# Attention scores and unmasked maxima of the own items' prefix groups as products over each head's own 64 rows

## The chip, the cores and the metric

The kernel runs on one Trainium2 chip, on 8 cores at once. Each core runs the same program on its own data: core 2b works for batch entry b on its first 512 positions, core 2b + 1 on its last 512. The metric is the device time of the slowest core in microseconds (us), and the median over runs is given. The engines of a core are called PE (matmul), PEld (weight load, beside PE), DVE (vector), ACT (scalar), POOL (GpSimd) and SP (DMA queue).

## The reference, cut to what matters

Layer 0 is a causal attention of 16 heads of 16 features in 4 key groups, beside a binarized linear layer; layer 1 is a gated cumulative mean and a gated MLP. The change touches the attention alone:

```python
q = _apply_rope(q, cos, sin)                       # 16 heads
k = jnp.repeat(_apply_rope(k, cos, sin), G, axis=1)  # 4 key groups, each for G = 4 heads
scores = jnp.einsum('bhqd,bhkd->bhqk', q, k)
scores = jnp.where(causal[None, None, :, :], -jnp.inf, scores)
attn = jax.nn.softmax(scores / sqrt(D), axis=-1)
out = jnp.einsum('bhqk,bhkd->bhqd', attn, v)
```

## The kernel before

**Data.** A core holds 1024 positions: the first 512 of its batch entry (the prefix) and its own 512. Each head's queries are split in pieces and stacked as 48 rows plus a shift row, in a half of 64 rows. `kept_qs` holds two heads for each pair, one in rows 0 to 63 and one in rows 64 to 127. `kept_ks[:, half, g]` holds the keys of key group g in the rows of one half, and zeros in the rows of the other half. A product over all 128 rows therefore adds zeros for the half that isn't meant.

**Items and groups.** The stage of phase_a2 works through eight items (key group, column half), in the order of `ITEMS`: (0,0), (1,0), (0,1), (1,1), (2,1), (3,1), (2,0), (3,0). Counted from 0, items 2 to 5 are the own items: 512 own queries against 8 key tiles of 128. Their key tiles j = 0 to 3 belong to the prefix and have no causal diagonal (the prefix groups); j = 4 to 7 lie on it. For each item n and key tile j there is a group of four scores S0 to S3, one for each head (i = 0 to 3); head i uses half i % 2 of the rows, so S0 and S2 use the lower, S1 and S3 the upper half.

**PE's order in a group.** PE's program is written out in code order. Score i waits until ACT has taken the exponential of the score three before (three PSUM banks in turn). Behind the score of i = 2 PE issues `weigh` of the group two before (here W): four products of 128 rows by 32 columns, each to its own 32 output partitions, in two passes each, so eight records. Behind the scores stand the units of the row maxima that `PLACED` puts there, for the next item. A unit is two products, one for each half, into two PSUM banks, and DVE reduces it (L723). Two sets of two banks are used in turn, so a unit waits until DVE has reduced the unit two before. A unit whose columns hold the causal diagonal (here D) also gets two products of 128 columns with a mask (L712); a unit without one (here U) is two products of 512 columns.

In items 2, 3 and 4 the prefix groups have this order on PE:

- j = 0 and 1: S0, S1, D, S2, W, U, S3
- j = 2 and 3: S0, D, S1, S2, W, U, S3

In item 5 there is no U in the prefix groups; j = 0 to 2 are S0, D, S1, S2, W, S3, and j = 3 is S0, S1, D, S2, W, S3. The units of the prefix groups are called U1 to U4 and D1 to D4 below, by the group j = 0 to 3 in which they stand.

**Other engines.** ACT takes the exponentials (L1159 in the prefix groups). DVE reduces the units and, behind the unit of (j, i) = (1, 1), turns and normalises the item before (L1296, L1304, L1308, L1315 for odd key groups). POOL splits a layer-1 weight in the first group or groups of an own item (L1113 and L1115, `SPLIT_AT`). The score products are at L1231, those of the units at L708, `weigh` at L1214. L400, L429 are products of an earlier stage, phase_a1: L429 is `stack`, products over 32 rows, whose four head pieces lie in four bands of 32 rows.

Of the kernel before, what the change touches and what calls it, by code (L numbers as in the profile page):

```python
# [26 lines left out]
P = 128  # L27
# [6 lines left out]
CW = 512  # L34
NC = S // CW
OWN = NC - 1
TC = CW // P
# [7 lines left out]
HALF = P // 2  # L45
# [624 lines left out]
ITEMS = [(0, 0), (1, 0), (0, 1), (1, 1), (2, 1), (3, 1), (2, 0), (3, 0)]  # L670
# [26 lines left out]
def unit_scores(ps, bank, u):  # L697

    return ps[:, bank:bank + 2, 0:u[3]]


def unit_products(nc, kept, scores, n, u):

    qs, ks, identb, future = (kept[m] for m in ("qs", "ks", "identb", "future"))
    g, (qt, pair, k0, width) = ITEMS[n][0], u
    diagonal = k0 + width == (qt + 1) * P
    for half in range(2):
        mm_ = nc.tensor.matmul(scores[:, half, :], qs[:, 2 * g + pair, qt * P:qt * P + P],  # L708
                               ks[:, half, g, k0:k0 + width], start=True, stop=not diagonal)
    if diagonal:  # L710
        for half in range(2):
            mm_ = nc.tensor.matmul(scores[:, half, width - P:width], identb[:, :], future[:, :],  # L712
                                   start=False, stop=True)
    return mm_
# [321 lines left out]
def phase_a2(nc, w_qkv, w_swiglu, packed, kept, early):  # L1036
    with ExitStack() as ctx:
# [3 lines left out]
        def sem(name):  # L1041
            return ctx.enter_context(nc.semaphore("t_" + name))

        ident, woh, wol, qs, ks, vv, x1, mx, mm = (kept[n] for n in
            ("ident", "woh", "wol", "qs", "ks", "vv", "x1", "mx", "mm"))
# [7 lines left out]
        ps = kept["ps"]  # L1053
# [3 lines left out]
        unit_ready, unit_done = sem("unit_ready"), sem("unit_done")  # L1057
# [7 lines left out]
        def unit_bank(unit):  # L1065

            return 2 * (unit % 2)

        def slot_uses(unit):

            return max(v + 1 for v in range(-1, unit) if v < 0 or unit_bank(v) == unit_bank(unit))

        def score_bank(u):
            return BANKS_S[u % len(BANKS_S)]

        class Count:
            unit = 0
# [3 lines left out]
        @block.sync  # L1081
        def _(sp):
            def load_early(i):
                which, k, first, n = EARLY[i]
                w = (w_qkv, w_swiglu)[which]
                if i >= STAGES:
                    sp.wait_ge(stage_lo, i - STAGES + 1)
                sp.dma_start(stage[:, i % STAGES, 0:n], w[k * P:k * P + P, first:first + n]).then_inc(stage_in[i % STAGES], 16)

            for i in range(STAGES):  # L1090
                load_early(i)
            for n, (g, c) in enumerate(ITEMS):
                if n:
                    sp.wait_ge(mt_done, n)
                    load_shift(nc, kept, n, mt[:, n % 2, :], shift_in[n % 2])
                if n in LOAD_AT:
                    load_early(LOAD_AT[n])
                if n == LOAD_SLICES_AT:

                    sp.wait_ge(stage_lo, len(EARLY))  # L1100
                    for i in range(2):
                        load_slice(sp, early, packed, i)
            for i in range(2, EARLY_LOADS):
                load_slice(sp, early, packed, i)
# [63 lines left out]
        @block.tensor  # L1168
        def _(pe):
            count = Count()  # L1170

            def max_unit(n, qt, pair, k0, width):
                g, c = ITEMS[n]
                if slot_uses(count.unit):
                    pe.wait_ge(unit_done, slot_uses(count.unit))
                scores = unit_scores(ps, unit_bank(count.unit), (qt, pair, k0, width))
                unit_products(nc, kept, scores, n, (qt, pair, k0, width)).then_inc(unit_ready, 1)
                count.unit += 1

            def out_unit(h):  # L1180

                if h == 0:
                    pe.wait_ge(al_done, OWN_PAIRS)
                pe.wait_ge(unit_done, count.unit - 1)
                for i in range(2):
                    r = slice((2 * h + i) * P, (2 * h + i + 1) * P)
                    for k in range(KE):
                        mm_ = three(nc, ps[:, 2 * (count.unit % 2) + i, 0:E], ah[OWN][:, k, r], al[OWN][:, k, r],
                                    woh[:, k, :], wol[:, k, :], k == 0, k == KE - 1)
                mm_.then_inc(unit_ready, 1)  # L1190
                count.unit += 1

            def max_rows(n):

                bank = score_bank(rows_block(n - 1))
                pe.wait_ge(exp_done, rows_block(n - 1) - len(BANKS_S) + 1)
                pe.wait_ge(mm_done, n)
                for t in range(TC):
                    mm_ = nc.tensor.transpose(ps[0:G, bank, t * P:t * P + P], mm[:, n % 2, t, :], ident[:, :])
                mm_.then_inc(mt_ready, 1)  # L1200

            def weigh(k):
                n, j = group_at(k)
                g, c = ITEMS[n]
                kt, off, diagonal = key_tiles(n)[j]
                if j == 0 and n:

                    pe.wait_ge(norm, (n - 1) * NORM + 1)
                if diagonal:
                    pe.wait_ge(causal_done, diagonals_upto(k))  # L1210
                else:
                    pe.wait_ge(exp_done, (k + 1) * G)
                for i in range(G):
                    mm_ = nc.tensor.matmul(ps[32 * i:32 * i + 32, BANK_O, off:CW], vv[:, g, kt, :],  # L1214
                                           pr[:, k % P_SLOTS, i, off:CW],
                                           start=(j == 0), stop=(j == len(key_tiles(n)) - 1))
                mm_.then_inc(pv_done, 1)

            for n, (g, c) in enumerate(ITEMS):
                if n:  # L1220
                    pe.wait_ge(shift_in[n % 2], (n + 1) // 2 * 32)
                for j, (kt, off, diagonal) in enumerate(key_tiles(n)):
                    k = groups_before(n) + j
                    for i in range(G):
                        u = G * k + i
                        if u == rows_block(n) and n + 1 < NI:
                            pe.wait_ge(mt_done, n + 1)
                        elif u >= len(BANKS_S):
                            pe.wait_ge(exp_done, u - len(BANKS_S) + 1)
                        if u >= FIRST_SCORES:  # L1230
                            nc.tensor.matmul(ps[:, score_bank(u), off:CW], ks[:, i % 2, g, kt * P:kt * P + P],  # L1231
                                             qs[:, 2 * g + i // 2, c * CW + off:c * CW + CW],
                                             start=True, stop=True).then_inc(score_ready, 1)
                        if u + 1 == rows_block(n) and n + 1 < NI:
                            max_rows(n + 1)
                        if i == 2 and k >= LAG:
                            weigh(k - LAG)
                        for m, unit in PLACED.get((n, j, i), ()):
                            max_unit(m, *unit)
                        if (n, j, i) in OWN_OUT_AT:  # L1240
                            out_unit(OWN_OUT_AT[n, j, i])
            turn_rows(nc, pe, early, TURN_F, columns, lambda t, k: early["xn"][:, t, k, :], ident)
            for k in range(GROUPS - LAG, GROUPS):
                weigh(k)


            pe.wait_ge(early["x_hi_done"], KE)
            for i in range(2):
                wait_slice(pe, early, i)
                hi, lo = early["ring"][i]  # L1250
                for k in range(KE):
                    nc.tensor.matmul(first_ug[:, i, :], hi[:, k, 0:P], early["xfh"][:, k, :], start=k == 0, stop=False)
                    nc.tensor.matmul(first_ug[:, i, :], lo[:, k, 0:P], early["xfh"][:, k, :], start=False, stop=False)
            pe.wait_ge(early["x_lo_done"], KE)
            for i in range(2):
                for k in range(KE):
                    mm_ = nc.tensor.matmul(first_ug[:, i, :], early["ring"][i][0][:, k, 0:P], early["xfl"][:, k, :],
                                           start=False, stop=k == KE - 1)
            mm_.then_inc(early["ug_ready"], 1)
# [632 lines left out]
```

## Time and profile before

| | us |
|---|---|
| median of 3 runs | 354.26 (354.25 to 354.32) |
| the profiled execution | 355.02 |
| its span, first to last instruction, slowest core | 353.3 |
| span of the eight cores | 350.9 to 353.3 |
| PE busy | 318.6 (90%) |
| DVE busy | 245.0 (69%) |
| ACT busy | 178.4 (50%) |
| POOL busy | 110.7 (31%) |

The profile is of one execution, on the slowest of its cores, core 4. Its time lies 1.7 us above its span and 0.8 us above the median of the runs. A matmul's end is modelled, so consecutive matmuls overlap in the records by their latency; what a product costs on PE is read from start to start.

### The profile page before, as it was taken

What the parts mean: (1) busy time and instruction counts of PE and PEld (TensorE: products, weight loads), DVE (VectorE), ACT (ScalarE), POOL (GpSimd) and SP (SyncE); (2) the same over time, 40 slices, a digit from 0 to 9 for tenths busy, and PEclk for the clock granted to TensorE, in tenths of its full rate; (3) what the DMA queues carried; (4) which work ended last, traced back from release to release, by engine and by line L of the source; (5) the groups of instructions that cost most, each with busy time, mean ns of one, the idle gap of its engine ahead of it and who ended that gap; (6) DMA issues with size and microseconds to landing.
All of it is one profiled execution on the core that took longest, in us unless ns stands there. A gap on an engine that the chain in (4) does not pass through costs nothing. (4 is left out here: it accounts for less than half of the span.)

```text
span 353.3 us, 4729 instructions; the slowest of 8 cores (350.9 to 353.3 us)
## 1 busy us (share of the span) xinstructions
PE 318.6 (90%) x1782; PEld 221.2 (63%) x1782; DVE 245.0 (69%) x335; ACT 178.4 (50%) x324; POOL 110.7 (31%) x109
## 2 busy tenths in 40 slices
PE   0878987699999999899998888799999999999995
PEld 0664766465645645445444356688877886788885
DVE  6599967778896785973549466997757899921113
ACT  2447550155577675756966452445269921253221
POOL 7044210011432502713312643338022023065330
PEclk9996999989999999989999698989999999999999
DMA  6800000500000102002210400124132220010001
GB/s 152 267 5 2 1 0 3 147 5 0 2 2 15 47 0 62 1 1 62 69 52 0 118 4 0 39 82 108 30 103 52 57 71 0 0 43 18 0 2 59
DMA packets 10510, 14.86 MB, mean 42 GB/s; under 512 B 2388, under 2 KB 5720, under 8 KB 10488
## 3 DMA queue, kind: packets, MB, share of 16 engines
q1 hardware_dynamic: 10488, 14.57, 15.2%
q8 instruction: 14, 0.23, 0.3%
q14 instruction: 8, 0.07, 0.1%
HBM read 13.97 MB, written 0.52 MB: 41 GB/s over the span
## 5 line engine op out<-in xcount | busy, mean ns | idle before, releaser
L723 DVE TENSOR_REDUCE kept_mx<-kept_ps 128x2 f32<-128x1024 f32 x64 | 62.8, 1019 | 18.5 <-PE kept_ps L708 17.1
L1162 ACT ACTIVATE t_pr<-kept_ps 128x512 f32<-128x512 f32 (+3 forms) x128 | 49.5, 438 | 46.4 <-PE kept_ps L1231 39.9
L1231 PE MATMUL kept_ps<-kept_qs,kept_ks 128*128 128x512 f32 (+3 forms) x189 | 62.2, 398 | 2.3 <-ACT t_pr L1162 1.1
L708 PE MATMUL kept_ps<-kept_ks,kept_qs 128*128 128x512 f32 (+3 forms) x192 | 55.5, 373 | 8.1 <-DVE kept_mx L723 4.8
L1126 POOL TENSOR_SCALAR_AFFINE_SELECT t_pr<-t_pr 128x512 f32<-128x512 f32 x32 | 21.8, 682 | 99.2 <-ACT t_pr L1162 99.2
L1231 PEld LDWEIGHTS kept_ps<-kept_qs,kept_ks 128*128 128x128 f32 x189 | 34.8, 198 | 25.9 <-ACT t_pr L1162 14.9
L708 PEld LDWEIGHTS kept_ps<-kept_ks,kept_qs 128*128 128x128 f32 x192 | 32.3, 194 | 28.5 <-DVE kept_mx L723 17.8
L1159 ACT ACTIVATE t_pr<-kept_ps,kept_prefix 128x512 f32<-128x512 f32 x64 | 39.3, 690 | 13.1 <-PE kept_ps L1231 12.7
L1214 PE MATMUL kept_ps<-t_pr,kept_vv 128*32 128x512 f32 (+3 forms) x384 | 43.1, 526 | 0.9 <-DVE t_ot L1296 0.9
L1709 DVE TENSOR_TENSOR b_gg<-kept_ps,b_gg 128x512 f32<-128x512 f32 x24 | 16.3, 680 | 36.2 <-ACT b_gg L1512 36.1
L723 DVE TENSOR_REDUCE kept_mm<-kept_ps 128x2 f32<-128x256 f32 (+3 forms) x32 | 25.9, 821 | 21.4 <-PE kept_ps L712 21.4
L1512 ACT ACTIVATE b_gg<-kept_ps 128x512 f32<-128x512 f32 x24 | 14.3, 595 | 35.8 <-PE kept_ps L57 35.8
L1664 PE MATMUL kept_ps<-b_down,b_gg 128*128 128x256 f32 x128 | 30.2, 379 | 0.0
L1664 PEld LDWEIGHTS kept_ps<-b_down,b_gg 128*128 128x128 f32 x128 | 24.2, 189 | 4.2 <-issue 0.5
L55 PE MATMUL kept_ps<-kept_ks,kept_qs 128*128 128x512 f32 x60 | 25.5, 424 | 1.0 <-DVE b_gg L1709 0.5
L57 PE MATMUL kept_ps<-kept_ks,kept_qs 128*128 128x512 f32 x60 | 23.5, 392 | 0.0
L56 PE MATMUL kept_ps<-kept_ks,kept_qs 128*128 128x512 f32 x60 | 23.4, 390 | 0.0
L712 PE MATMUL kept_ps<-kept_future,kept_identb 128*128 128x128 bf16 x128 | 18.7, 229 | 0.0
L935 POOL TENSOR_TENSOR kept_qs<-early_stage,kept_qs 128x1024 fp32r<-128x1024 f32 x4 | 10.9, 2724 | 23.0 <-ACT kept_qs L927 23.0
L935 POOL TENSOR_TENSOR kept_qs<-early_bits,kept_qs 128x1024 fp32r<-128x1024 f32 x3 | 7.8, 2599 | 25.3 <-ACT kept_qs L927 25.3
L1214 PEld LDWEIGHTS kept_ps<-t_pr,kept_vv 128*32 128x32 f32 x384 | 8.0, 112 | 12.1 <-issue 6.3
L55 PEld LDWEIGHTS kept_ps<-kept_ks,kept_qs 128*128 128x128 f32 x60 | 11.4, 190 | 5.4 <-DVE b_gg L1709 1.9
(224 smaller groups left out, 605.3 us busy)
## 6 DMA issues: line engine op xcount, KB each, us to landing
early_stage<-in_w_swiglu SPq DMA_DIRECT2D x4, 512.0 KB, 3.8
early_stage<-in_gu_codes SPq DMA_DIRECT2D x8, 256.0 KB, 2.6
early_stage<-in_gu_scales SPq DMA_DIRECT2D x64, 32.0 KB, 2.0
a_xb<-in_x SPq DMA_DIRECT2D x2, 512.0 KB, 8.3
early_stage<-in_dn_codes SPq DMA_DIRECT2D x4, 256.0 KB, 2.6
early_stage<-in_dn_scales SPq DMA_DIRECT2D x32, 32.0 KB, 2.0
b_raw_out<-in_w_out SPq DMA_DIRECT2D x2, 512.0 KB, 4.7
early_stage<-in_w_qkv SPq DMA_DIRECT2D x2, 384.0 KB, 6.0
```

The costliest lines, as they stand in the source:

```text
L55: nc.tensor.matmul(out, lh, rh, start=start, stop=False, **more)
L56: nc.tensor.matmul(out, ll, rh, start=False, stop=False, **more)
L57: return nc.tensor.matmul(out, lh, rl, start=False, stop=stop, **more)
L708: mm_ = nc.tensor.matmul(scores[:, half, :], qs[:, 2 * g + pair, qt * P:qt * P + P], ks[:, half, g, k0:k0 + width], start=True, stop=not d ...
L712: mm_ = nc.tensor.matmul(scores[:, half, width - P:width], identb[:, :], future[:, :], start=False, stop=True)
L723: return nc.vector.tensor_reduce(dst, scores, AX_X, ALU.max)
L1126: nc.gpsimd.affine_select(out=d, in_=d, compare_op=ALU.is_ge, fill=0.0, base=0, pattern=[[0, G], [1, P]], channel_multiplier=-1)\
L1159: nc.scalar.activation(pr[:, k % P_SLOTS, i, off:CW], ps[:, score_bank(G * k + i), off:CW], ACT.Exp, bias=masked, scale=float(D) ** -0.5). ...
L1162: nc.scalar.activation(pr[:, k % P_SLOTS, i, off:CW], ps[:, score_bank(G * k + i), off:CW], ACT.Exp, scale=float(D) ** -0.5).then_inc(exp_ ...
L1214: mm_ = nc.tensor.matmul(ps[32 * i:32 * i + 32, BANK_O, off:CW], vv[:, g, kt, :], pr[:, k % P_SLOTS, i, off:CW], start=(j == 0), stop=(j = ...
L1231: nc.tensor.matmul(ps[:, score_bank(u), off:CW], ks[:, i % 2, g, kt * P:kt * P + P], qs[:, 2 * g + i // 2, c * CW + off:c * CW + CW], star ...
L1664: mm = nc.tensor.matmul(ps[:, BANK_OUT + t // 2, (t % 2) * E:(t % 2) * E + E], gg[:, u % FRING, r], whole, start=u == 0 and t % 2 == 0, st ...
```

## The change

With `narrow`, a product takes only the 64 rows of its own half from both operands, instead of all 128. That holds for all 64 scores of the prefix groups of items 2 to 5 (`narrow_block`), and for the 24 products of the 12 units U placed in those groups. The units D there, their masks, `weigh`, and all products elsewhere stay over 128 rows. The rows left out hold zeros in the keys, so the result is the same. No instruction is added, removed or moved: on each engine the 4729 instructions of a core stand in the same order, with the same waits, as before; only the row extent of 88 products differs. Behind the change, the products of 64 rows stand in items 2 to 4 in this order (64-row ones in brackets, with the half l or u): j = 0 and 1: [S0 l] [S1 u] D [S2 l] W [U l, U u] [S3 u]; j = 2 and 3: [S0 l] D [S1 u] [S2 l] W [U l, U u] [S3 u].

```diff
--- before.py
+++ after.py
@@ -699,14 +699,24 @@
     return ps[:, bank:bank + 2, 0:u[3]]
 
 
-def unit_products(nc, kept, scores, n, u):
+def half_rows(half):
+    return slice(HALF * half, HALF * half + HALF)
+
+
+def narrow_block(n, j):
+
+    return ITEMS[n][1] == OWN and j < TC
+
+
+def unit_products(nc, kept, scores, n, u, narrow=False):
 
     qs, ks, identb, future = (kept[m] for m in ("qs", "ks", "identb", "future"))
     g, (qt, pair, k0, width) = ITEMS[n][0], u
     diagonal = k0 + width == (qt + 1) * P
     for half in range(2):
-        mm_ = nc.tensor.matmul(scores[:, half, :], qs[:, 2 * g + pair, qt * P:qt * P + P],
-                               ks[:, half, g, k0:k0 + width], start=True, stop=not diagonal)
+        rows = half_rows(half) if narrow and not diagonal else slice(0, P)
+        mm_ = nc.tensor.matmul(scores[:, half, :], qs[rows, 2 * g + pair, qt * P:qt * P + P],
+                               ks[rows, half, g, k0:k0 + width], start=True, stop=not diagonal)
     if diagonal:
         for half in range(2):
             mm_ = nc.tensor.matmul(scores[:, half, width - P:width], identb[:, :], future[:, :],
@@ -1169,12 +1179,12 @@
         def _(pe):
             count = Count()
 
-            def max_unit(n, qt, pair, k0, width):
+            def max_unit(n, qt, pair, k0, width, narrow):
                 g, c = ITEMS[n]
                 if slot_uses(count.unit):
                     pe.wait_ge(unit_done, slot_uses(count.unit))
                 scores = unit_scores(ps, unit_bank(count.unit), (qt, pair, k0, width))
-                unit_products(nc, kept, scores, n, (qt, pair, k0, width)).then_inc(unit_ready, 1)
+                unit_products(nc, kept, scores, n, (qt, pair, k0, width), narrow).then_inc(unit_ready, 1)
                 count.unit += 1
 
             def out_unit(h):
@@ -1222,21 +1232,22 @@
                 for j, (kt, off, diagonal) in enumerate(key_tiles(n)):
                     k = groups_before(n) + j
                     for i in range(G):
+                        rows = half_rows(i % 2) if narrow_block(n, j) else slice(0, P)
                         u = G * k + i
                         if u == rows_block(n) and n + 1 < NI:
                             pe.wait_ge(mt_done, n + 1)
                         elif u >= len(BANKS_S):
                             pe.wait_ge(exp_done, u - len(BANKS_S) + 1)
                         if u >= FIRST_SCORES:
-                            nc.tensor.matmul(ps[:, score_bank(u), off:CW], ks[:, i % 2, g, kt * P:kt * P + P],
-                                             qs[:, 2 * g + i // 2, c * CW + off:c * CW + CW],
+                            nc.tensor.matmul(ps[:, score_bank(u), off:CW], ks[rows, i % 2, g, kt * P:kt * P + P],
+                                             qs[rows, 2 * g + i // 2, c * CW + off:c * CW + CW],
                                              start=True, stop=True).then_inc(score_ready, 1)
                         if u + 1 == rows_block(n) and n + 1 < NI:
                             max_rows(n + 1)
                         if i == 2 and k >= LAG:
                             weigh(k - LAG)
                         for m, unit in PLACED.get((n, j, i), ()):
-                            max_unit(m, *unit)
+                            max_unit(m, *unit, narrow_block(n, j))
                         if (n, j, i) in OWN_OUT_AT:
                             out_unit(OWN_OUT_AT[n, j, i])
             turn_rows(nc, pe, early, TURN_F, columns, lambda t, k: early["xn"][:, t, k, :], ident)
```

## Rows read from the trace of the kernel before

**Rows 1.** Cores: span and mean granted clock; then line L1159 on cores 0 and 4

```profile
core 2: 352.5 us, clock 0.964
core 4: 353.3 us, clock 0.960
...
L1159 ACT ACTIVATE t_pr<-kept_ps,kept_prefix x64: 677/688/731, 94.0 to 174.5; 128x512 f32<-128x512 f32 x64
...
L1159 ACT ACTIVATE t_pr<-kept_ps,kept_prefix x64: 678/688/728, 94.5 to 176.6; 128x512 f32<-128x512 f32 x64
```

**Rows 2.** Windows, prefix groups of items 2 to 5: length, PE, PEld, DVE, ACT, POOL

```profile
93.98:106.30 12.32, 11.58 (x73) 6.62 (x72) 10.61 (x13) 9.12 (x15) 5.88 (x5) 1.00 0.01 1
117.87:129.38 11.51, 11.51 (x73) 6.64 (x72) 9.64 (x12) 9.12 (x15) 4.02 (x3) 1.00 0.01 1
140.96:156.28 15.32, 13.10 (x74) 7.33 (x72) 12.20 (x13) 9.23 (x15) 7.38 (x5) 0.89 0.00 1
166.30:176.38 10.08, 10.08 (x66) 5.11 (x66) 5.67 (x7) 9.37 (x16) 4.01 (x3) 1.00 0.25 55
```

**Rows 3.** PE's timeline in group j = 3 of item 3: start, length

```profile
126.38 0.62 PE L708 MATMUL kept_ps<-kept_ks,kept_qs 128*128 128x512 f32 x2
...
126.94 0.72 PE L1231 MATMUL kept_ps<-kept_qs,kept_ks 128*128 128x512 f32 x2
...
127.58 1.07 PE L1214 MATMUL kept_ps<-t_pr,kept_vv 128*32 128x512 f32 x8
...
128.58 0.74 PE L708 MATMUL kept_ps<-kept_ks,kept_qs 128*128 128x512 f32 x2
...
129.15 0.62 PE L1231 MATMUL kept_ps<-kept_qs,kept_ks 128*128 128x512 f32 x2
```

**Rows 4.** Timeline of item 3: DVE's run of work, and PE's unit U3 behind it

```profile
120.41 2.13 DVE L723 TENSOR_REDUCE kept_mx<-kept_ps 128x2 f32<-128x1024 f32 x2 [0.52 <-PE kept_ps L708]
...
123.83 2.08 DVE L723 TENSOR_REDUCE kept_mx<-kept_ps 128x2 f32<-128x1024 f32 x2
...
125.33 0.74 PE L708 MATMUL kept_ps<-kept_ks,kept_qs 128*128 128x512 f32 x2
```

**Rows 5.** Timelines of items 2, 3, 4: DVE's L1308, POOL's L1115, PE's unit U3

```profile
99.59 0.74 DVE L1308 TENSOR_TENSOR t_nm<-t_ot,t_rc 128x256 f32<-128x256 f32 x1
...
102.25 0.73 PE L708 MATMUL kept_ps<-kept_ks,kept_qs 128*128 128x512 f32 x2 [0.74 <-DVE kept_mx L723]
...
123.48 0.43 DVE L1308 TENSOR_TENSOR t_nm<-t_ot,t_rc 128x256 f32<-128x256 f32 x1
...
146.58 2.24 DVE L1308 TENSOR_TENSOR t_nm<-t_ot,t_rc 128x256 f32<-128x256 f32 x1
...
146.14 2.39 POOL L1115 TENSOR_TENSOR early_swl<-early_stage,early_swh 128x1024 fp32r<-128x1024 f32 x1
...
150.73 0.74 PE L708 MATMUL kept_ps<-kept_ks,kept_qs 128*128 128x512 f32 x2 [2.22 <-DVE kept_mx L723]
```

**Rows 6.** ACT's timeline: group j = 3 of item 3, and item 5 from its first score

```profile
126.34 2.42 ACT L1159 ACTIVATE t_pr<-kept_ps,kept_prefix 128x512 f32<-128x512 f32 x4 [0.76 <-PE kept_ps L1231]
...
166.85 6.09 ACT L1159 ACTIVATE t_pr<-kept_ps,kept_prefix 128x512 f32<-128x512 f32 x10
```

**Rows 7.** PE's timeline in phase_a1, products over 32 rows between others

```profile
33.70 0.50 PE L429 MATMUL kept_ps<-a_qh,a_pick 32*128 32x512 f32 x4
34.04 0.41 PE L429 MATMUL kept_ps<-a_ql,a_pick 32*128 32x512 f32 x4
34.37 0.73 PE L400 MATMUL kept_ps<-a_xh,a_wh 128*128 128x512 f32 x2
...
41.40 0.73 PE L429 MATMUL kept_ps<-a_qh,a_pick 32*128 32x512 f32 x4
41.97 0.63 PE L429 MATMUL kept_ps<-a_ql,a_pick 32*128 32x512 f32 x4
42.53 0.51 PE L443 MATMUL kept_ps<-a_browh,a_ones 128*128 128x512 f32 x1
```

## The prediction

> **What bounds the kernel now.** I read the spans of the cores first, then the windows of the four stretches in which products become narrow, and only then PE's timeline inside one group, because the change shortens nothing but PE's work there. The slowest core needs 353.3 us of span [rows 1]; the four stretches together take 49.2 us of it, 14% [rows 2]. In items 3 and 5 PE is busy for the whole window, in items 2 and 4 it is idle for 0.74 and 2.22 us. DVE and ACT are close behind: in item 3 they are busy for 9.64 and 9.12 of 11.51 us. So PE sets the pace, but a gain of PE meets the next engine after 10 to 20%. The two idle times stand at one place: unit U3 waits for DVE's reduction of U2 [rows 5].
>
> In group j = 3 of item 3, PE issues D4 at 126.38, the scores S1 and S2 at 126.94, `weigh` at 127.58, U4 at 128.58 and S3 at 129.15 [rows 3]. `weigh` and the way out of it take 1.00 us. U4's two products take 0.57 us from start to start, of which 0.10 is a weight load that comes late behind `weigh` (below), so a product of 512 columns costs 0.235 us.
>
> **What a product over half the rows saves.** The number of rows doesn't shorten a product: four products over 32 rows begin within one row of the timeline and last 0.50 us together, each as long as any other. What it gives is that two products in different bands of rows run at the same time. The trace shows that in `stack`: four products in four bands take 0.34 us (33.70 to 34.04), and where the order lets only two bands meet, four take 0.57 and then 0.56 us (41.40, 41.97, 42.53) [rows 7]. The second is our case: four products in the time of two, plus 0.10 us. So each adjacent pair of a lower and an upper product should save one slot, 0.235 us. Two 64-row products do not stand in the trace; their bounds are 0 (no overlap) and 0.235, and I take 0.235, as the row with two bands is nearest.
>
> **What it costs: changes of extent.** Where the extent of rows changes, the next weight load is not taken ahead. From the last products over 32 rows to the first over 128 it takes 0.33 us (34.04 to 34.37) instead of 0.235, so 0.09 to 0.10; and the first wave behind a change takes 0.34 us instead of 0.235 (33.70 to 34.04), another 0.10 [rows 7]. That makes 0.19 us for a change. From the masks to a score the weights come late already (the two scores at 126.94 need 0.64 us up to 127.58, of which 0.09 is the change to `weigh` [rows 3]), so there I count 0.09 alone. `weigh` changes the shape before and behind itself in both kernels and adds nothing.
>
> The Trainium skill says in "TensorEngine Tiling (Array Packing)", Key Properties, that a change of tiling mode, not merely of the tile, drains the engine. The page "TensorE: Matmul & The Clock Gate", Part 2, puts the draining at some 128 cycles, an estimate of 0.05 us at 2.4 GHz; by it an item's ten changes would cost 0.5 us instead of the sum below. The rows show the drain and the late weight load behind it, about four times as much, and they decide.
>
> **One item, PE alone.** Changes: one on entering item n (0.19), two around each of D1 to D4 (0.19 + 0.09 = 0.28, four times 1.12), one on leaving (0.19): 1.50 us. Overlaps in items 2 to 4: S0 with S1 in j = 0; S3 with the next S0, three times; S1 with S2 in j = 2 and 3; the two products of U1 to U4: ten, 2.35 us. PE alone would gain 0.85 us in each of items 2 to 4. In item 5, with no U, the overlaps are S1 with S2 (three) and S3 with S0 (three): 1.41 us against 1.50, a loss of 0.09.
>
> **What of it counts.** Item 3: up to U1's reduction PE comes out even (entry 0.19, D1 0.28, less two overlaps 0.47). From there DVE works without a pause from 120.41 until it has reduced U2; that is an estimate of 1.19 us (4/7 of 2.08, by columns) behind 123.83, so 125.02. PE issues U3 at 125.33 [rows 4], and with some 0.06 us for the signal it can come 0.23 us earlier and no more, though PE's own sum is 0.26. From U3 on: U3's pair 0.235 and S3 with S0 0.235 gain, D4 costs 0.28, S1 with S2 and U4's pair gain 0.47, leaving costs 0.19. That is 0.23 + 0.47 - 0.28 + 0.47 - 0.19 = 0.70 us. ACT holds: four exponentials take 2.42 us, behind 0.76 us of idle time [rows 6].
>
> Items 2 and 4: U3 is late because DVE's L1308 is held while POOL's L1115 runs. L1308 takes 0.43 us in item 3, 0.74 in item 2 and 2.24 in item 4, where it ends 0.29 us behind POOL's operation (146.58 + 2.24 = 148.82; 146.14 + 2.39 = 148.53) [rows 5]. POOL's operations begin with the item and not with PE's progress, so U3's time stays and whatever PE gains before it becomes a longer wait: 0.74 grows to about 1.0, 2.22 to 2.5. What stands behind U3 counts: 0.47 - 0.28 + 0.47 - 0.19 = 0.47 us, twice.
>
> Item 5: ACT runs ten exponentials without a gap, 6.09 us [rows 6]. Entry and D1 make the first scores late (0.19 + 0.28 - 0.235 = 0.24); the overlaps in j = 1 and 2 can't be used against a full ACT; j = 3 and leaving cost 0.28 + 0.19 - 0.235 = 0.24. Bounds are a loss of 0.1 (PE's sum) and of 1.5 (no overlap of use). ACT can make good a little where it is idle, so I take a loss of 0.4.
>
> Sum: 0.47 + 0.70 + 0.47 - 0.40 = 1.24 us. The own groups between the stretches take 11.57 and 11.58 us (106.30 to 117.87, 129.38 to 140.96 [rows 2]), the same behind two different stretches, so they neither eat nor add; what follows item 5 is started by these items and moves with them. The profiled execution would go from 355.02 to 353.8 us, the median, 0.76 below it, from 354.26 to 353.0.
>
> **The clock.** TensorE's granted clock is a lever of the same size. In item 4 core 4 was granted 0.89 of full speed over the window, the lower level behind the 2.22 us wait; from the first to the last masked exponential it takes 82.1 us and core 0, whose clock did not fall there, 80.5 [rows 1]. So the fall costs 1.6 us. The longer wait may bring it to cores that were spared, such as core 2 with 352.5 us, and the moved wait may spare core 4. If all cores pay, the slowest would be core 2 with 352.5 + 1.6 - 1.24 = 352.9, a gain of 0.4; if the slow ones are spared too, up to 2.8.
>
> **Rivals.** 0.2% is 0.7 us, about what a measurement tells from no change.
>
> *Gain as summed, 353.0 us* (351.9 to 353.5): 0.45.
>
> *Eaten by the waits, 353.9 us* (353.6 to 354.9): the clock falls on further cores, or changes cost 0.09 more throughout: three stand behind U3 in each of items 2 to 4 (0.8 us together), and item 5 would lose 0.8 more for its ten or so. For it: three engines lie within 21% of each other in item 3 [rows 2]. Chance 0.25.
>
> *Slower, 358 us:* two products of 64 rows don't overlap, and only changes stay. Behind U3 in items 2 and 4 they cost 0.47 each, in item 3 1.50 less the slack of 0.23, in item 5 1.50: 3.7 us. Against it speak the two-band rows [rows 7]; for it, that those bands are of 32 rows. It decides as soon as fewer than six of ten overlaps come about (1.50 / 0.235). With smaller forms (half of the overlaps, 355.2): 0.20.
>
> *DVE slips ahead of POOL, 350 us:* if a change costs 0.10 less than I take, U1 is reduced 0.4 us earlier, and in item 4 DVE's L1308 at 146.58 comes before POOL's L1115 at 146.14 [rows 5]. The 2.22 us wait and the low clock behind it go: 1.24 + 2.2 and more. It needs every change cheap: 0.10.
>
> So faster than by 0.2% has 0.55, within it 0.25, slower 0.20. For 8 in 10 the range reaches from 351.2, a gain of 3 us, to 355.4, the half-overlap case; the likeliest case's own range is 351.9 to 353.5.
>
> **What would show it.** In the profile after, the scores of these stretches carry 64 rows; the second product of a pair should start within 0.02 us of the first, and S3 and the next S0 too. The windows should be 11.85, 10.8, 14.85 and 10.5 us for items 2 to 5, with about 1.0 and 2.5 us of idle time before U3 in items 2 and 4. A step of 0.19 should stand at D and at the score behind it. I am wrong if pairs start 0.235 apart, if a change costs 0.3 or more, or if the windows shrink and the span doesn't, which would be the clock.

## The result, and the profile after

The changed kernel takes **356.13 us** (355.97 to 357.16, four runs) against 354.25 us for the kernel before beside it: a ratio of 1.0061, with an interval of 1.0046 to 1.0075. It is slower by 0.6%. Medians below are of all runs, while ratios leave out executions in which half of the chip was disturbed; in one profiled execution of that kind (the units D narrow too) the windows are read on a core of the undisturbed half.

The profiled execution took 355.97 us, 0.95 us more than that of before; its slowest core is core 6. First, three of the cores (span and mean granted clock):

```profile
core 2: 351.0 us, clock 0.970
...
core 4: 349.7 us, clock 0.975
...
core 6: 354.2 us, clock 0.956
```

Five of the eight cores end earlier than the same core did before (core 4: 353.3 [rows 1]), the mean of the spans is 351.5 us against 352.1, and still the slowest core is 0.9 us later. So TensorE's clock has to be looked at, and cores with the full and with the lower clock apart. The windows of the prefix groups of items 2 to 5, and last the whole stretch from item 2 to the start of item 6, on core 7, which had the full clock throughout this stretch (columns as in [rows 2]; the last three are granted clock, DMA share and GB/s):

```profile
93.44:105.31 11.87, 10.97 (x73) 4.87 (x72) 10.52 (x13) 9.18 (x15) 5.78 (x5) 1.00 0.01 1
117.10:128.05 10.95, 10.91 (x73) 4.87 (x72) 9.62 (x12) 9.17 (x15) 3.93 (x3) 1.00 0.01 1
139.84:153.22 13.38, 10.99 (x73) 4.86 (x72) 12.02 (x13) 9.19 (x15) 7.29 (x5) 1.00 0.00 1
163.46:174.36 10.90, 10.90 (x66) 4.54 (x65) 5.67 (x7) 9.45 (x16) 3.99 (x3) 1.00 0.24 71
93.44:185.92 92.48, 88.94 (x586) 43.17 (x585) 64.01 (x77) 66.36 (x133) 31.38 (x30) 1.00 0.10 30
```

The same of core 6, the slowest, in item 4, in the part of it with the lower clock, and over the whole stretch:

```profile
140.46:155.23 14.77, 12.38 (x74) 5.11 (x73) 12.22 (x13) 9.19 (x15) 7.28 (x5) 0.89 0.00 1
152.10:158.90 6.80, 6.80 (x28) 2.41 (x26) 3.75 (x4) 4.08 (x8) 1.28 (x1) 0.50 0.00 0
94.08:189.56 95.48, 91.94 (x586) 44.12 (x585) 63.94 (x77) 66.41 (x133) 31.37 (x30) 0.96 0.10 29
```

The stretch of core 4:

```profile
92.37:187.36 94.99, 91.58 (x586) 43.98 (x585) 64.20 (x77) 66.31 (x133) 31.36 (x30) 0.96 0.11 29
```

In the kernel before, core 0 had the full clock over the same stretch (first the stretch, then item 4), and core 4 the lower one in item 4 (the stretch, and a part of item 4):

```profile
93.46:185.96 92.50, 89.14 (x586) 49.07 (x584) 64.44 (x77) 66.02 (x133) 31.54 (x30) 1.00 0.10 30
140.42:154.21 13.79, 11.57 (x73) 6.63 (x72) 12.09 (x13) 9.12 (x15) 7.38 (x5) 1.00 0.00 1
```

```profile
93.98:188.03 94.05, 90.67 (x585) 49.78 (x584) 64.56 (x77) 66.13 (x133) 31.60 (x30) 0.98 0.11 29
151.40:154.60 3.20, 3.20 (x13) 1.73 (x15) 2.48 (x3) 1.89 (x4) 0.00 (x0) 0.50 0.01 3
```

Three things are to be read. **At full clock the change is worth nothing:** 92.48 us against 92.50. **At the lower clock (0.50, so 1.2 of 2.4 GHz) it costs:** the stretch takes 95.48 us on core 6, 3.00 more than on core 7; before, the fall cost 94.05 - 92.50 = 1.55 us. It now lasts 6.80 us instead of some 3.4 (the row above shows 3.20 of them). Both begin behind the wait in item 4. **The longer fall alone does not make the slowest core:** cores 2 and 4 have it too (0.72 from 147 to 159 us, as core 6; core 4's stretch takes 94.99 us), and they end at 351.0 and 349.7 us. From 185 to 205 us they are granted the full clock, where core 6, and core 7 too, have 0.83; core 6 has both falls.

PE's timeline of item 3 on core 6 shows that the products did what was meant (start, length; lines L718, L722, L1224 and L1242 are L708, L712, L1214 and L1231 of before):

```profile
122.43 0.44 PE L1242 MATMUL kept_ps<-kept_qs,kept_ks 64*128 64x512 f32 x2
122.81 0.61 PE L718 MATMUL kept_ps<-kept_ks,kept_qs 128*128 128x384 f32 x2
...
126.59 0.49 PE L1242 MATMUL kept_ps<-kept_qs,kept_ks 64*128 64x512 f32 x2
127.02 1.06 PE L1224 MATMUL kept_ps<-t_pr,kept_vv 128*32 128x512 f32 x8
128.01 0.50 PE L718 MATMUL kept_ps<-kept_ks,kept_qs 64*128 64x512 f32 x2
128.35 0.83 PE L1242 MATMUL kept_ps<-kept_qs,kept_ks 64*128 64x512 f32 x2
```

A pair takes one slot: U4 gives way to S3 after 0.34 us (128.01 to 128.35), 0.235 and the 0.10 of late weights behind `weigh`, where two products over 128 rows took 0.57 [rows 3]. S1 with S2 take 0.43 up to `weigh` (126.59 to 127.02) instead of 0.64. S3 and the next S0 overlap too (the pair at 122.43 lasts 0.44). The page "TensorE: Matmul & The Clock Gate", Part 3, of the Trainium skill says that matmuls in different groups of rows run at the same time; here this holds for two bands of 64 rows (U4's two products last 0.50 us together).

And the places where the extent changes cost more than I had reckoned. Item 5 shows it at full clock, after (core 7) and before (core 0), D1, its masks and the scores behind them:

```profile
163.89 0.61 PE L718 MATMUL kept_ps<-kept_ks,kept_qs 128*128 128x384 f32 x2
164.34 0.28 PE L722 MATMUL kept_ps<-kept_future,kept_identb 128*128 128x128 bf16 x2
164.56 0.50 PE L1242 MATMUL kept_ps<-kept_qs,kept_ks 64*128 64x512 f32 x2
```

```profile
164.52 0.51 PE L708 MATMUL kept_ps<-kept_ks,kept_qs 128*128 128x384 f32 x2
164.87 0.29 PE L712 MATMUL kept_ps<-kept_future,kept_identb 128*128 128x128 bf16 x2
164.97 0.71 PE L1231 MATMUL kept_ps<-kept_qs,kept_ks 128*128 128x512 f32 x2
```

D to its masks takes 0.45 us instead of 0.35 (+0.10, the late weights), masks to the score 0.22 instead of 0.10 (+0.12). Ahead of D, in item 3, the pair at 122.43 needs 0.38 up to D, 0.14 above the 0.235 of a slot. A trip around D thus costs 0.10 + 0.12 + 0.14 = 0.36 us; the forecast had 0.28. The page "TensorEngine Tiling (Array Packing)", Key Properties, of the Trainium skill says that a change of tiling mode drains the engine, and the 0.14 ahead of D agrees with it. Most of the price (0.22) stands behind that: D's weight load begins with D itself (163.88, PEld on core 7), where before it began 0.23 us ahead of it (164.29, core 0).

The wait before U3 in item 4, on core 6: POOL's split, DVE's product that it holds up, and U3.

```profile
145.53 2.38 POOL L1125 TENSOR_TENSOR early_swl<-early_stage,early_swh 128x1024 fp32r<-128x1024 f32 x1
...
146.06 2.13 DVE L1319 TENSOR_TENSOR t_nm<-t_ot,t_rc 128x256 f32<-128x256 f32 x1
...
150.10 0.50 PE L718 MATMUL kept_ps<-kept_ks,kept_qs 64*128 64x512 f32 x2 [2.26 <-DVE kept_mx L733]
...
150.44 0.40 PE L1242 MATMUL kept_ps<-kept_qs,kept_ks 64*128 64x512 f32 x2
...
150.96 0.30 PEld L718 LDWEIGHTS kept_ps<-kept_ks,kept_qs 128*128 128x128 f32 x2 [0.56 <-DVE kept_mx L733]
```

It is 2.26 us, about as before [rows 5], not the 2.5 of the forecast. The last two rows are S3 with the next S0, and D4's weights: D4, too, waits for DVE here, for the reduction of D3. It comes 0.52 us behind the pair, where D3 of item 3, which waits for nothing, came after 0.38 (122.43 to 122.81).

### The profile page after: what moved, and what is told of

Read it like the earlier page. It is cut to its first block and busy times, and to the rows that moved or that the text cites. A ratio compares the mean times of both kernels' runs of the same rounds, so it can differ in the third digit from the quotient of the medians.

```text
span 354.2 us, 4729 instructions; the slowest of 8 cores (349.6 to 354.2 us)
## 1 busy us (share of the span) xinstructions
PE 319.7 (90%) x1782; PEld 215.2 (61%) x1782; DVE 243.7 (69%) x335; ACT 178.5 (50%) x324; POOL 110.8 (31%) x109
## 5 line engine op out<-in xcount | busy, mean ns | idle before, releaser
L718 PE MATMUL kept_ps<-kept_ks,kept_qs 128*128 128x512 f32 (+4 forms) x192 | 55.9, 398 | 7.9 <-DVE kept_mx L733 4.4
L1242 PE MATMUL kept_ps<-kept_qs,kept_ks 64*128 64x512 f32 (+4 forms) x189 | 59.7, 412 | 2.1 <-ACT t_pr L1172 1.1
L718 PEld LDWEIGHTS kept_ps<-kept_ks,kept_qs 128*128 128x128 f32 (+1 forms) x192 | 30.5, 198 | 32.1 <-DVE kept_mx L733 19.7
L1242 PEld LDWEIGHTS kept_ps<-kept_qs,kept_ks 128*128 128x128 f32 (+1 forms) x189 | 31.9, 197 | 29.5 <-ACT t_pr L1172 14.9
L1224 PE MATMUL kept_ps<-t_pr,kept_vv 128*32 128x512 f32 (+3 forms) x384 | 44.2, 537 | 0.9 <-DVE t_ot L1307 0.9
L722 PE MATMUL kept_ps<-kept_future,kept_identb 128*128 128x128 bf16 x128 | 18.9, 231 | 0.0
L1224 PEld LDWEIGHTS kept_ps<-t_pr,kept_vv 128*32 128x32 f32 x384 | 8.0, 112 | 11.9 <-issue 5.4
L1475 POOL TENSOR_TENSOR kept_ks<-b_gg,kept_ks 128x512 fp32r<-128x512 f32 x7 | 9.0, 1290 | 18.2 <-ACT kept_ks L1531 18.2
```

The lines of the kernel that those rows point to most:

```text
L718: mm_ = nc.tensor.matmul(scores[:, half, :], qs[rows, 2 * g + pair, qt * P:qt * P + P], ks[rows, half, g, k0:k0 + width], start=True, stop ...
L1242: nc.tensor.matmul(ps[:, score_bank(u), off:CW], ks[rows, i % 2, g, kt * P:kt * P + P], qs[rows, 2 * g + i // 2, c * CW + off:c * CW + CW] ...
```

## Experiments

Two theories stood against each other. *Clock theory*: at full clock the change is worth about nothing, and the time is lost where the slowest core's clock falls longer behind the wait in item 4. *Price theory* (called work theory in the expectations): the changes of extent, in item 5 above all, cost more than the overlaps give, and that makes the time. The runs were made on several chips, each beside the kernel before on the same chip.

### One half alone: no overlap, only changes

```diff
-                        rows = half_rows(i % 2) if narrow_block(n, j) else slice(0, P)
+                        rows = half_rows(0) if narrow_block(n, j) and i % 2 == 0 else slice(0, P)
...
-                            max_unit(m, *unit, narrow_block(n, j))
+                            max_unit(m, *unit, False)
```

> Only S0 and S2 of the prefix groups are narrow, so no pair of a lower and an upper product stands side by side and only changes of extent remain: three in each group, twelve in an item, two of them behind masks. If a change costs the 0.19 us of the prediction (0.09 behind masks), item 3's window grows from 11.51 to 13.4 us; if it costs 0.23 (0.12 behind masks), as the kernel after seems to show, to 13.9; if a change is free and only the waits matter, it stays at 11.5.

One run: 361.97 us, where the kernel before took 356.04 on that chip. Item 3 on core 0, at full clock, as PE's window:

```profile
119.82:133.38 13.56, 13.56 (x74) 6.54 (x74) 9.88 (x12) 9.37 (x15) 3.95 (x3) 1.00 0.01 1
```

Item 3 has twelve changes and grows from 11.51 to 13.56: 0.17 us for each. So narrow rows without a partner cost and give nothing. The window lies nearer to the 13.4 expected with the forecast's prices (0.19, and 0.09 behind masks) than to the 13.9 expected with 0.23 and 0.12.

### Items 2 to 4 alone

```diff
-    return ITEMS[n][1] == OWN and j < TC
+    return ITEMS[n][1] == OWN and j < TC and n < 5
```

> The change without item 5. Work theory (the products of items 2 to 5 cost 2 us more): item 5's window comes back from 10.89 to 10.07 us, nothing else moves, the time is 0.8 us under the changed kernel, 355.3, still slower than before. Clock theory (the products cost nothing in sum, and the slowest core's granted clock makes the difference): from the start of item 2 to the start of item 6 a core with full clock needs 91.7 instead of 92.5 us, and the time lies anywhere from 352.5 to 356 as the low clock falls, with the slowest core the one of the lowest mean clock.

The ratio is 0.9995 (0.9966 to 1.0025): no difference from before. Item 5 and the stretch on core 7, at full clock there, then the slowest core:

```profile
162.85:172.91 10.06, 10.06 (x65) 5.09 (x66) 5.67 (x7) 9.36 (x16) 4.01 (x3) 1.00 0.21 56
92.93:184.57 91.64, 87.88 (x585) 43.60 (x585) 64.01 (x77) 66.26 (x133) 31.41 (x30) 1.00 0.10 30
```

```profile
core 6: 355.5 us, clock 0.951
```

Item 5 is back at its old 10.06 us, and the stretch is 0.86 us shorter than before's 92.50. That is the price theory's part: item 5 gave away what items 2 to 4 had won. But the 0.86 us does not reach the time. The two slowest cores have the lower clock behind the wait in item 4, core 1 (354.9 us) for some 6.8 us and core 6 for some 10.2 us (0.50 from 150.4 to 160.5). On this chip the kernel before itself takes 356.04 us, with its slowest core at a clock of 0.950 to 0.960 in most runs, lower than beside most other runs of this document; where its clock falls here, no trace shows.

### Without the wait in item 4: the split moved, before and after

```diff
-SPLIT_AT = {(2, 0): 0, (2, 1): 1, (3, 0): 2, (4, 0): 3, (4, 1): 4, (5, 0): 5}
+SPLIT_AT = {(2, 0): 0, (2, 1): 1, (3, 0): 2, (4, 0): 3, (4, 4): 4, (5, 0): 5}
```

POOL's operation goes from group 1 to group 4 of item 4, once in the kernel before, once in the changed one.

> The kernel before with POOL's second split of item 4 moved from j = 1 to j = 4, so DVE's L1308 in item 4 meets no POOL operation. Both theories: L1308 takes 0.43 us there, U3 comes without the wait of 2.2 us, item 4's window falls from 13.8 to 15.3 us to 11.5 to 11.8 on every core, with full clock. The time falls by 2.2 to 3.8 us, if nothing else takes the gain; 350.5 to 352.

> The changed kernel with the same move of POOL's split. Clock theory: without the stall of item 4 no core falls to the low clock there, and it is within 0.7 us of the kernel before with the same move. Work theory: it stays 1.5 to 2 us slower than the kernel before with the same move, with the slowest cores' clocks alike.

Before with it: 352.79 us, 0.9915 (0.9889 to 0.9942) of the kernel before. After with it: 353.04 us, 0.992 (0.9896 to 0.9945). The stretch on core 3 of the first, then of the second:

```profile
95.16:185.83 90.67, 89.13 (x585) 49.10 (x584) 62.59 (x77) 66.02 (x133) 31.49 (x30) 1.00 0.10 30
```

```profile
93.55:184.30 90.75, 88.93 (x585) 43.19 (x585) 62.33 (x77) 66.45 (x133) 31.33 (x30) 1.00 0.11 30
```

Every core keeps the full clock in this stretch, which is 90.67 against 90.75 us, and the times are 0.25 us apart, less than the 0.2% that can be told. Cores 0 to 3 of this chip are granted 0.81 from 238 to 250 us, in both kernels; cores 4 to 7 have 1.00 there, and their mean spans over the runs are 347.9 and 348.0 us, so this does not hide a difference. Without the wait the change does nothing. That is what the clock theory expected: its cost needs the wait in item 4. The changed kernel with the wait was not run on this chip.

### The changed kernel again

No edit; whether the clock falls on the slowest core by chance.

> The changed kernel, unaltered, beside the kernel before in turns on one chip. If it is slower of itself, the ratio repeats at 1.004 to 1.008. If the difference came from which cores were granted the low clock in those executions, it is same here, 0.997 to 1.003, with the mean of all cores' spans alike within 0.5 us and the time in each execution following the lowest mean clock of a core.

The ratio is 1.0072 (1.0047 to 1.0097): it repeats. What I had expected if the clock fell by chance, that it might come out the same as before, is refuted. The loss is the slowest core's: the mean of the eight spans is 351.9 us against 351.3 before, the slowest span 355.4 against 352.7 (median of the runs). In six of seven runs the slowest core shows 354.4 to 355.8 us at a clock of 0.951 to 0.956, in most runs of before 352.3 to 353.4 at 0.959 to 0.968. In the profiled execution, which is the seventh (353.98 us), core 0 has the longer fall in item 4, and ends at 350.1 us, 2.1 us before the slowest core:

```profile
139.01:154.94 15.93, 13.64 (x73) 5.68 (x72) 12.41 (x13) 9.17 (x15) 7.30 (x5) 0.79 0.00 1
```

### Item 4 wide

```diff
-    return ITEMS[n][1] == OWN and j < TC
+    return ITEMS[n][1] == OWN and j < TC and n != 4
```

> The change without item 4. In the changed kernel some cores have the low clock for 6.8 us in item 4, where the kernel before has 3.4 or none. If the narrow products behind the stall draw that, no core here has 6.8 us there, and the time is that of the kernel before within 0.2%. If it is only that item 4 starts at another moment, some cores still have 6.8 us there and the time stays 1.5 to 2.5 us over the kernel before. Work from item 2 to item 6 at full clock: 92.6 to 92.8.

354.54 us, 1.0005 (0.9993 to 1.0016): the loss is gone. The stretch at full clock (core 2), and item 4 on a core whose clock fell (core 5):

```profile
92.17:184.85 92.68, 89.26 (x585) 45.00 (x585) 64.24 (x77) 66.25 (x133) 31.41 (x30) 1.00 0.10 30
```

```profile
139.44:154.79 15.35, 13.11 (x73) 6.92 (x72) 12.21 (x13) 9.22 (x15) 7.38 (x5) 0.89 0.00 1
```

At full clock this kernel has 0.20 us *more* work than the changed one, and it stands at 1.0005 of before where that stands at 1.0061. The profiles with item 4 narrow and the wait in it (the changed kernel twice, items 2 to 4 alone, and four cores of the units D narrow too, below) show 10 of 28 cores with a longer low stretch in item 4: nine of about 6.8 us and one of 10.2. Those of before, of this kernel and of the next one show none of 24, only about 3.4 us or nothing. The next one has narrow units there and wide scores, so it is with narrow scores behind the wait that the longer fall comes. Why, no run here shows. The changed kernel was not run on this chip; a part of the chip in the difference is unlikely (before takes 354.22 us here, and took 354.25 and 354.39 beside the changed kernel), but not excluded.

### Units narrow, scores wide

```diff
-                        rows = half_rows(i % 2) if narrow_block(n, j) else slice(0, P)
+                        rows = slice(0, P)
```

> Only the units U of the prefix groups are narrow, the scores stay at 128 rows. A group with U saves one overlap (0.235) and pays one change, from U to S3 (0.22 as the changed kernel shows it): item 3's window stays at 11.4 to 11.5 us, item 5's at 10.07. If an overlap were worth more than a change, item 3 would fall by 0.4 us or more.

One run: 352.62 us beside 354.22. Item 3 on core 6:

```profile
116.94:128.33 11.39, 11.39 (x74) 5.87 (x73) 9.91 (x12) 9.10 (x15) 4.00 (x3) 1.00 0.01 1
```

In item 3 four overlaps give 0.12 us more than the changes around them take (11.51 to 11.39): a pair alone just pays for its own way in and out. One run has no interval, so of the time nothing follows.

### The units D narrow too

```diff
-        rows = half_rows(half) if narrow and not diagonal else slice(0, P)
+        rows = half_rows(half) if narrow else slice(0, P)
```

Only D's masks stay over 128 rows in these groups.

> The change with the products of the units D in the prefix groups over 64 rows as well (their masks stay at 128 rows). The number of changes of extent is the same, but the two products of each D overlap: up to 0.235 us each, less where DVE paces. Item 3's window falls from 10.95 to about 10.4 us, item 5's from 10.89 to about 10.4. If changes were not what eats the gain, it would fall by 1 us or more. Work from item 2 to item 6 at full clock: 90.5 to 91.5 us where the changed kernel has 92.5.

354.61 us, 0.9989 (0.9969 to 1.001). Items 3 and 5 on core 5:

```profile
115.78:126.40 10.62, 10.56 (x74) 4.36 (x73) 9.59 (x12) 9.06 (x15) 3.93 (x3) 1.00 0.01 2
163.18:173.28 10.10, 10.08 (x65) 4.09 (x64) 5.67 (x7) 9.28 (x16) 3.98 (x3) 1.00 0.19 54
```

D's own pair overlaps and the change ahead of D is gone: item 3 falls by another 0.33 us (to 10.62, where about 10.4 was expected), item 5 by 0.80, to where it was before. On the same chip the changed kernel stood at 1.0072, so this one is some 0.8% faster than that, and level with before. Three of the four readable cores (4, 6 and 7) have the longer fall behind the wait in item 4, 0.72 from 147 to 159 us, and end at 348.3 to 351.0 us, with the full clock from 185 to 205 us: again the longer fall alone does not make a slow core.

### Everything narrow, in all items

```diff
-    return ITEMS[n][1] == OWN and j < TC
+    return True
...
-        rows = half_rows(half) if narrow and not diagonal else slice(0, P)
+        rows = half_rows(half) if narrow else slice(0, P)
```

> All scores and all unit products of the eight items over 64 rows; only masks, weigh and the transposes stay at 128. No change of extent is left at the entry and the end of the prefix groups, and the own groups gain overlaps too. If the changes of extent cost what the overlaps give, this wins clearly: own groups from 11.58 to about 10.8 us, from item 2 to item 6 about 89 us at full clock, the time 2 to 4 us under the kernel before. If ACT and DVE already pace these stretches, the gain is under 1 us.

358.62 us, 1.0075 (1.004 to 1.011): the most overlap, and slower, where 2 to 4 us less were expected. Core 4 from 60 to 100 us and over the stretch of items 2 to 5, then core 5 in item 2:

```profile
60.00:100.00 40.00, 35.92 (x223) 17.35 (x223) 33.31 (x40) 19.89 (x45) 10.30 (x12) 0.83 0.15 34
93.11:179.22 86.11, 82.80 (x587) 35.10 (x584) 62.72 (x77) 65.73 (x134) 31.72 (x30) 1.00 0.10 32
```

```profile
101.33:116.26 14.93, 14.93 (x75) 6.37 (x73) 10.44 (x12) 9.59 (x16) 5.79 (x5) 0.58 0.00 1
```

The own items are 6.4 us shorter on core 4, but in the prefix items before them the clock is lower (0.83 from 60 to 100 us, where core 4 of before was granted 0.96), and core 5 has the lower one from 65.9 to 113.7 us. The same with the split moved came to 350.45 us in one execution and to 357.79, 357.93 and 358.58 in three, and settles nothing:

> The same with POOL's second split of item 4 moved to j = 4. Against the run with all products narrow it saves the stall of item 4, 2 us or more, and against the kernel before with the moved split 1 to 2.5 us: 350 to 352, or 0.985 to 0.99 of the kernel before.

### The own items narrow throughout

```diff
-    return ITEMS[n][1] == OWN and j < TC
+    return ITEMS[n][1] == OWN
...
-        rows = half_rows(half) if narrow and not diagonal else slice(0, P)
+        rows = half_rows(half) if narrow else slice(0, P)
```

> All scores and unit products issued within items 2 to 5 over 64 rows, the own groups and the units D included; items 0, 1, 6 and 7 stay at 128 rows, since with all items narrow the low clock stood in those (65 to 78 and 187 to 198 us, up to 48 us on the slowest cores). Work theory as it now stands: entry and end of the prefix groups cost nothing any more, the own groups take 10.7 instead of 11.58 us, item 4 slips ahead of POOL and takes 11 us; from item 2 to item 6 a core needs 86 to 87 us instead of 92.5, all at full clock, and the time is 347.5 to 349.5 us. If narrow products draw the low clock wherever they stand, the windows PEclk of items 2 to 5 fall under 0.95 and the time stays at 352 or more.

**346.62 us**, a ratio of 0.9768 (0.9745 to 0.979): faster than both kernels, and a little below the 347.5 to 349.5 expected. Windows of items 3 and 4 and the stretch, on core 0:

```profile
113.49:123.77 10.28, 10.21 (x75) 4.32 (x73) 9.47 (x11) 9.36 (x16) 4.00 (x3) 1.00 0.01 2
134.48:145.43 10.95, 10.24 (x74) 4.26 (x73) 10.16 (x12) 9.37 (x16) 7.46 (x5) 1.00 0.01 1
91.36:177.35 85.99, 83.14 (x585) 35.34 (x584) 62.57 (x77) 65.61 (x133) 31.73 (x30) 1.00 0.11 32
```

The timeline of item 4 on that core, DVE's product, POOL's second split and U3:

```profile
139.81 0.42 DVE L1319 TENSOR_TENSOR t_nm<-t_ot,t_rc 128x256 f32<-128x256 f32 x1
```

```profile
139.99 2.47 POOL L1125 TENSOR_TENSOR early_swl<-early_stage,early_swh 128x1024 fp32r<-128x1024 f32 x1
```

```profile
142.15 0.50 PE L718 MATMUL kept_ps<-kept_ks,kept_qs 64*128 64x512 f32 x2 [0.58 <-DVE kept_mx L733]
```

The work is 6.5 us less than before's 92.50, and the own groups have their part: those of item 3 take 10.71 us (123.77 to 134.48) instead of 11.58. DVE's product now begins at 139.81, ahead of POOL's split at 139.99, and takes 0.42 us; U3 waits for 0.58 us instead of 2.2, and no core's clock falls in items 3 to 5.

Is it the wait that was won? The same kernel with the split moved as above:

> As with all of items 2 to 5 narrow, and POOL's second split of item 4 moved to j = 4. If item 4 has already slipped ahead of POOL without the move, the move gives nothing: the same within 0.3%. If not, it gives 1.5 to 2.5 us more.

346.12 us, 0.9771 (0.9757 to 0.9785): the same. With the wait gone already, moving the split adds nothing.

## Why the prediction was wrong

It gave 353.0 us as the likeliest, with 355.4 as its upper end, and 356.13 came out. Two of its steps failed. The sum of the items, 1.24 us, came to nothing: it took a trip around D too cheap, let everything behind U3 count, and credited an overlap in item 5 that ACT does not see. And the step on the clock took the price of a fall as fixed, 1.6 us, where it now lasts longer and costs 3.00.

**What held.** Pairs of 64 rows overlap fully (0.34 us instead of 0.57 for U4), S3 and the next S0 too. The rival of 358 us, no overlap, is refuted in its mechanism, though the kernel is slower.

**The sum, 1.24 us, came to 0.02.** By items, the window and the own groups behind it, core 0 before (12.28, 11.51, 13.79 and 10.06 us) against core 7 after. The own groups follow from the windows' ends and starts: 105.31 to 117.10 makes 11.79, before 11.59. Plus is time gained.

| item | predicted | window | own groups | measured |
|---|---|---|---|---|
| 2 | +0.47 | +0.41 | -0.20 | +0.21 |
| 3 | +0.70 | +0.56 | -0.21 | +0.35 |
| 4 | +0.47 | +0.41 | -0.21 | +0.20 |
| 5 | -0.40 | -0.84 | +0.10 | -0.74 |
| sum | +1.24 | | | +0.02 |

- *0.28 for a trip around D* was 0.36: 0.24 at D instead of 0.19, and 0.12 behind the masks instead of 0.09. Item 3 has four trips, and these 4 x 0.08 = 0.32 us are nearly all of the 0.35 missing there.
- *What stands behind U3 counts* failed in part in items 2 and 4: D4 waits for DVE's reduction of D3, so most of what S3 with the next S0 gains is waited away. In item 4 on core 6 the pair to D4 takes 0.52 us instead of 0.38. These 0.14 and the 0.08 of D4's trip make most of the 0.26 missing in each; the rest is not taken apart.
- *The own groups neither eat nor add* failed too: those of items 2 to 4 take 0.20 us more. About half of the price of entering and leaving, which the sum had counted, stands there and not in the windows: on core 7 against core 0, from the last unit to the first score of item 3 PE takes 0.60 us instead of 0.51, and the group behind its last narrow score (j = 4) 3.35 instead of 3.23.
- *Item 5's loss of 0.40* was 0.74. The sum credited the overlap of S1 with S2 against the delay of the first scores. But ACT waits for S1, and S2's gain comes behind it. ACT's exponentials after (core 7) and before (core 0) show it:

```profile
164.05 0.69 ACT L1169 ACTIVATE t_pr<-kept_ps,kept_prefix 128x512 f32<-128x512 f32 x1 [0.21 <-PE kept_ps L1242]
165.09 6.14 ACT L1169 ACTIVATE t_pr<-kept_ps,kept_prefix 128x512 f32<-128x512 f32 x10 [0.35 <-PE kept_ps L1242]
```

```profile
164.78 6.67 ACT L1159 ACTIVATE t_pr<-kept_ps,kept_prefix 128x512 f32<-128x512 f32 x11
```

ACT idles for 0.21 + 0.35 us in the first group, where it had no gap, so this alone is some 0.5 us of the loss.

**The clock.** The forecast had the fall cost 1.6 us and spread to further cores at worst: 353.9 us. It did spread: behind the wait in item 4, 4 of 8 cores have the lower clock in the profile of before, 7 and 5 of 8 in the two of the changed kernel. But the forecast took the price for fixed. The runs showed 1.55 us before and 3.00 now, since the fall lasts about twice as long on some cores, and the slowest core's time is the metric. With item 4 wide (work 92.68 us) the loss is gone; with the wait gone (90.75 against 90.67) it is, too. So it takes both, the narrow products and the wait, as far as runs on different chips can show it; what in them makes the chip grant the lower clock for longer stays open. Not all is accounted for, either: the medians are 1.9 us apart, the two slowest cores' stretches 1.43, and whether a core's clock falls once more behind the stretch (core 6, not cores 2 and 4) also decides; what sets that, no run shows.

**The waits before U3** were to grow to 2.5 us in item 4. The measured 2.26 means that PE hardly came earlier to it: what the overlaps gave before U3, the entry and D1 to D3 took. The rival in which DVE slips ahead of POOL did not happen here. It did in the own items narrow throughout, where with the shorter own groups it came to 346.62 us, below the 350 it promised.

## What to carry to other kernels

Halving the rows pays by pairs and is paid for at each change of extent: count both, and make whole stretches narrow, which only the masks and `weigh` interrupt (2.3% faster in the own items), rather than single products among wide ones (nothing at full clock). And try which stretches: with all items narrow the kernel was 0.75% slower. Credit an overlap only where the second product of the pair is the one waited for, and follow a change of extent beyond the edge of the window that is measured. Read the work at full clock and the slowest core's clock apart: a change of no worth at full clock lost 0.6%, and the runs put that down to the clock of the slowest core.

## What the runs showed of the hardware that was not expected

- A round trip around one unit over 128 rows costs 0.36 us, more than a whole pair gives (0.235). Only 0.14 of it stands ahead of the unit; 0.22 stands behind its start, where the weights come late.
- With everything narrow, the granted clock was 0.83 on core 4 from 60 to 100 us, against 0.96 before, though PE was busy for as long (35.92 us, 35.66 before). A kernel with 6.4 us less work in its main stretch was 0.75% slower. The same products in the own items alone had the full clock in items 3 to 5 on all cores.
- DVE's product of 0.42 us takes 2.13 when it begins 0.53 us after POOL's split, and 0.42 when it begins 0.18 us ahead of it: which of two engines comes first was worth 1.7 us.
